# Routed expert layers: weights of all experts resident, steps of 128 slots, TensorE's steps written out

### What is the reference?

```python
# third layer: 8 experts, inner size 352, gated
topk_w, topk_i = jax.lax.top_k(softmax(x @ gate_w.T), 2)      # weights renormalised
for e in range(8):
    w_e = jnp.sum(jnp.where(topk_i == e, topk_w, 0.0), axis=-1)
    gated = silu(x @ w_gate[e]) * (x @ w_up[e])
    out = out + w_e[:, None] * (gated @ w_down[e])
# fourth layer: 16 routed experts, inner size 256, and 2 shared ones for every token
rt_mid = gelu(einsum('th,ehd->ted', xt, Wrt_up))
routed_out = einsum('ted,edh->th', rt_mid * gate[:, :, None], Wrt_down)
```

### What was edited?

The split weights of all experts of a layer stay in SBUF (16 experts of the last, 8 of the third): each is loaded and split once, in the first `n_exp` steps, through a few staging buffers. Every expert now has at least one step, so that step s never needs an expert above s. A step has 128 slots: 39 steps in the third layer, 47 in the last. The gathered rows are the stationary operand of the up matmuls and the weights move, so the middle comes out with slots on partitions and TensorE transposes it. On TensorE all steps are written out, waits are on constants, and each step reads its expert's number into a register, which then stands in the addresses of its up and down matmuls. The other engines keep a loop behind the filling steps. To make room, the split context is copied to HBM in the first layer and read back before the last attention, and the routing tiles have one column a step instead of two.

```diff
-SLOTS = 256
+SLOTS = 128
...
+        c.link(v.tensor_scalar(self.need[:], self.need[:], -ROUND, 1.0, ALU.add, ALU.max))
...
+    NPC = n_up + 1
+    PIECE = max(KD * inner, NC * D)
+    NST, NBK = (3, 4) if gated else (5, 5)
+    TAIL = 3
...
+        up16 = [sb(f"up16{h}", [P, n_exp, n_up, KD, inner], F16) for h in "hl"]
+        dn16 = [sb(f"dn16{h}", [P, n_exp, NC, D], F16) for h in "hl"]
+        stage = sb("stage", [P, NST, PIECE])
+        back = stage[:].rearrange("p s f -> p (s f)")[:, 0:NBK * 2 * D].rearrange("p (b j d) -> p b j d", j=2, d=D)
+        cur, g = sb("cur", [P, 2], I32), sb("g", [P, 2, D])
+        y16 = [sb(f"y16{h}", [P, 2, KD, P], F16) for h in "hl"]
+        mid = sb("mid", [P, 2, NC * P])
+        mid16 = [sb(f"mid16{h}", [P, 2, NC, P], F16) for h in "hl"]
+        o32 = sb("o32", [P, 2, D])
+        pT, pM = ps("yT", [P, KD, P]), ps("midT", [P, NC, P])
+        pu = [ps(f"pu{i}", [P, n_up, 512]) for i in range(2)]
+        po = [ps(f"po{i}", [P, D]) for i in range(2)]
...
+            for s in range(n_exp):
+                step(s, s % 2)
+            with engine.Fori(n_exp // 2, (NS - TAIL) // 2) as i:
+                step(i * 2, 0)
+                step(i * 2 + 1, 1)
+            for s in range((NS - TAIL) // 2 * 2, NS):
+                step(s, s % 2)
...
+            def load(e, i):
+                q = e * NPC + i
+                if q >= NST:
+                    sp.wait_ge(w_ready, pieces_split(q - NST))
+                if i < n_up:
+                    src = [w_up[i][first_expert + e].rearrange("(k p) i -> p k i", p=P)]
+                else:
+                    src = [w_down[first_expert + e, 0:full * P, :].rearrange("(c p) n -> p c n", p=P)]
+                    src += [w_down[first_expert + e, full * P:inner, :]] if rest else []
+                for a, b in zip(staged(e, i), src):
+                    sp.dma_start(a, b).then_inc(w_in[q % NST], 16)
...
+            def step(s, w):
+                if filling(s) and s + 2 < n_exp:
+                    load(s + 2, 0)
+                if from_step(s, 2):
+                    store(s - 2, w)
+                if filling(s) and s + 2 < n_exp:
+                    for i in range(1, NPC):
+                        load(s + 2, i)
...
+            def expert_of(s):
+                return pe.value_load(step_expert[0:1, s:s + 1], min_val=0, max_val=n_exp - 1)
+
+            def rows_transposed(s, w):
+                pe.wait_ge(g_in[w], 8 * turns(s, w))
+                if from_step(s, 1):
                     pe.wait_ge(yl_done, s)
+                for k in range(KD):
+                    last = nc.tensor.transpose(pT[:, k, :], g[:, w, k * P:(k + 1) * P], env.id32[:])
+                last.then_inc(g_T, 1)
+
+            def up(s, w, e, some):
+                for i in some:
+                    a, h = passes[i]
                     for k in range(KD):
+                        for j in range(n_up):
+                            last = nc.tensor.matmul(pu[w][:, j, 0:inner], y16[a][:, w, k, :], up16[h][:, bass.ds(e, 1), j, k, :],
+                                                    start=(i == 0 and k == 0), stop=(i == 2 and k == KD - 1))
+                if some[-1] == 2:
+                    last.then_inc(up_done, 1)
+
+            def middle_transposed(s, w):
+                pe.wait_ge(mid_done, s + 1)
+                if from_step(s, 1):
+                    pe.wait_ge(lo_done, s)
+                for c in range(NC):
+                    last = nc.tensor.transpose(pM[:, c, :], mid[:, w, c * P:(c + 1) * P], env.id32[:])
+                last.then_inc(mid_T, 1)
+
+            def down(s, w, e):
+                if filling(s):
+                    pe.wait_ge(w_ready, pieces_split(s * NPC + n_up))
+                if from_step(s, 2):
+                    pe.wait_ge(o_done, s - 1)
+                pe.wait_ge(lo_done, s + 1)
+                i = 0
+                for c, n in enumerate(chunks):
+                    for a, b in passes:
+                        last = nc.tensor.matmul(po[w][:], mid16[a][0:n, w, c, :], dn16[b][0:n, bass.ds(e, 1), c, :],
+                                                start=(i == 0), stop=(i == len(passes) * NC - 1))
+                        i += 1
+                last.then_inc(dn_done, 1)
+
+            if rest:
+                pe.wait_ge(padded, 1)
+            rows_transposed(0, 0)
+            e, before = expert_of(0), None
+            for s in range(NS):
+                w = s % 2
+                if s + 1 < NS:
+                    rows_transposed(s + 1, 1 - w)
+                if filling(s):
+                    pe.wait_ge(w_ready, pieces_split(s * NPC + n_up - 1))
                 pe.wait_ge(yl_done, s + 1)
+                if s >= 2:
+                    pe.wait_ge(mid_done, s - 1)
+                up(s, w, e, (0,))
+                if s:
+                    middle_transposed(s - 1, 1 - w)
+                up(s, w, e, (1, 2))
+                if s:
+                    down(s - 1, 1 - w, before)
+                if s + 1 < NS:
+                    e, before = expert_of(s + 1), e
+            middle_transposed(NS - 1, w)
+            down(NS - 1, w, e)
...
+            def weights_high(e, some):
+                for i in some:
+                    q = e * NPC + i
+                    act.wait_ge(w_in[q % NST], arrivals(q))
+                    for a, b in zip(of_piece(e, i, up16[0] if i < n_up else dn16[0]), staged(e, i)):
+                        nc.scalar.activation(a, b, ACT.Copy, scale=SW).then_inc(w_hi, 1)
+
+            def first_half(s, w):
+                act.wait_ge(up_done, s + 1)
+                if from_step(s, 2):
+                    act.wait_ge(mid_T, s - 1)
                 if gated:
+                    nc.scalar.activation(mid[:, w, 0:inner], pu[w][:, 0, 0:inner], ACT.Silu, scale=s_up).then_inc(sil_done, 1)
                 else:
+                    nc.scalar.activation(mid[:, w, 0:inner], pu[w][:, 0, 0:inner], ACT.Gelu, scale=s_up).then_inc(mid_done, 1)
+
+            def middle_high(s, w):
+                act.wait_ge(mid_T, s + 1)
+                if from_step(s, 2):
+                    act.wait_ge(dn_done, s - 1)
+                nc.scalar.activation(mid16[0][:, w, :, :], pM[:], ACT.Copy, scale=smid).then_inc(hi_done, 1)
 
             def results(s, w):
                 act.wait_ge(stored[w], 8 * turns(s, w))
+                act.wait_ge(dn_done, s + 1)
+                nc.scalar.activation(o32[:, w, :], po[w][:], ACT.Copy).then_inc(o_done, 1)
+            def step(s, w):
+                more = filling(s) and s + 1 < n_exp
+                if from_step(s, 2):
+                    results(s - 2, w)
+                if before_end(s, 1):
+                    y_high(s + 1, 1 - w)
+                if from_step(s, 1):
+                    middle_high(s - 1, 1 - w)
+                if more:
+                    weights_high(s + 1, (0,))
+                first_half(s, w)
+                if more:
+                    weights_high(s + 1, range(1, NPC))
...
+            def weights_low(e, some):
+                for i in some:
+                    q = e * NPC + i
+                    tiles = (up16 if i < n_up else dn16)
+                    dve.wait_ge(w_hi, pieces_split(q))
+                    for a, b, c in zip(of_piece(e, i, tiles[1]), staged(e, i), of_piece(e, i, tiles[0])):
+                        nc.vector.scalar_tensor_tensor(out=a, in0=b, scalar=SW, in1=c, op0=ALU.mult, op1=ALU.subtract
+                                                       ).then_inc(w_ready, 1)
+
+            def second_half(s, w):
+                dve.wait_ge(sil_done, s + 1)
+                half = mid[:, w, 0:inner]
+                nc.vector.scalar_tensor_tensor(out=half, in0=pu[w][:, 1, 0:inner], scalar=s_up, in1=half, op0=ALU.mult,
+                                               op1=ALU.mult).then_inc(mid_done, 1)
+
+            def middle_low(s, w):
+                dve.wait_ge(hi_done, s + 1)
+                nc.vector.scalar_tensor_tensor(out=mid16[1][:, w, :, :], in0=pM[:], scalar=smid, in1=mid16[0][:, w, :, :],
+                                               op0=ALU.mult, op1=ALU.subtract).then_inc(lo_done, 1)
+
+            def step(s, w):
+                more = filling(s) and s + 1 < n_exp
+                if before_end(s, 1):
+                    y_low(s + 1, 1 - w)
+                if from_step(s, 1):
+                    middle_low(s - 1, 1 - w)
+                if more:
+                    weights_low(s + 1, (0,))
                 if gated:
+                    second_half(s, w)
+                if more:
+                    weights_low(s + 1, range(1, NPC))
...
+                    a, c = tile[:, :, b * S:(b + 1) * S], kept[:, :, b * S:(b + 1) * S]
+                    if rope:
+                        sp.dma_start(a, c).then_inc(w["ctx_in"][b], 16)
+                    else:
+                        sp.dma_start(c, a).then_inc(ctx_out, 16)
```

(118 more changed lines are left out.)

182 lines of the change are left out of this document (48 added, 134 removed).

### What did one profiled run look like?

How to read it: one execution, slowest core, us unless ns; L and a number is a source line. 1 busy time by engine, 2 the same in 40 slices (tenths; PEclk the granted TensorE clock), 3 DMA queues, 4 the chain that set the end, 5 groups by cost and what they waited for, 6 DMA issues and landing times. The chain is left out here.

```text
span 3181.2 us, 40940 instructions
## 1 busy us (share of the span) xinstructions
PE 2462.9 (77%) x14030; PEld 1173.9 (37%) x14030; DVE 2189.4 (69%) x3435; ACT 1618.2 (51%) x2246; POOL 1120.6 (35%) x807
## 2 busy tenths in 40 slices
PE   2987998899969935676675599937888889797992
PEld 1541332444434301222223477724512222344661
DVE  6656775445456898999996666655588888446664
ACT  2553554154332755555542355535557777433773
POOL 5675766011001235666662222135541000002444
PEclk9987999899979957898896799968989999998996
DMA  3632220220000000000001577743622100313997
GB/s 127 197 152 76 84 84 28 96 86 1 1 4 12 1 0 1 0 0 0 0 0 54 185 241 242 236 132 123 225 103 81 54 15 15 107 41 124 318 298 237
DMA packets 161700, 300.72 MB, mean 95 GB/s; under 512 B 33539, under 2 KB 79375, under 8 KB 159622
## 3 DMA queue, kind: packets, MB, share of 16 engines
q1 hardware_dynamic: 138646, 219.23, 19.8%
q0 software_dynamic: 22896, 79.44, 8.4%
HBM read 206.08 MB, written 92.27 MB: 94 GB/s over the span
## 5 line engine op out<-in xcount | busy, mean ns | idle before, releaser
L1831 DVE TENSOR_REDUCE ac_nmax<-ac_M 128x1 f32<-128x512 f32 (+1 forms) x768 | 492.0, 677 | 93.3 <-PE ac_M L1664 88.9
L1813 ACT ACTIVATE ac_PT<-ac_S 128x1024 f32<-128x1024 f32 x384 | 388.3, 1021 | 205.7 <-PE ac_S L1691 171.2
L3404 POOL TENSOR_TENSOR sc_hc<-sc_h,sc_cs 128x1024 f32<-128x1024 f32 x128 | 300.6, 2355 | 157.1 <-DVE sc_h L3519 101.5
L3519 DVE TENSOR_TENSOR_SCAN sc_h<-sc_dA,sc_dB 128x1024 f32<-128x1024 f32 x128 | 292.1, 2282 | 12.3 <-ACT sc_dA L3485 12.3
L3439 PE MATMUL sc_y<-sc_hc,ident 128*128 128x512 f32 x512 | 257.6, 630 | 18.1 <-DVE x_res L3535 15.8
L3485 ACT ACTIVATE sc_dA<-ss_delta,sc_A 128x511 f32<-128x511 f32 x256 | 166.0, 682 | 29.5 <-DVE sc_h L3519 28.7
L3417 PE MATMUL sc_b<-ss_bc,sc_sel 128*128 128x512 f16 x128 | 54.6, 426 | 152.2 <-DVE sc_dB L3511 120.6
L3490 ACT ACTIVATE sc_cs<-sc_c 128x512 f32<-128x512 f32 x128 | 76.2, 596 | 184.0 <-POOL sc_hc L3404 181.0
L3511 DVE TENSOR_TENSOR sc_dB<-ss_du,sc_b 128x1024 f32<-128x1024 f32 x128 | 156.1, 1220 | 17.7 <-PE sc_b L3417 7.1
L730 DVE SCALAR_TENSOR_TENSOR mo_up16l<-mo_up,mo_up16h 128x1408 f16<-128x1408 f32 (+1 forms) x77 | 112.6, 1464 | 70.4 <-ACT mo_up16h L670 70.3
L1664 PE MATMUL ac_M<-KT,QT 64*128 64x512 f16 (+1 forms) x384 | 135.8, 429 | 31.9 <-DVE ac_nmax L1831 17.2
(11 more groups left out here) (607 smaller groups left out, 6044.9 us busy)
## 6 DMA issues: line engine op xcount, KB each, us to landing
keys_t<-ap_kto SPq DMA_DIRECT2D x32, 512.0 KB, 2.7
queries_t<-ap_qto SPq DMA_DIRECT2D x32, 512.0 KB, 2.7
mo_up<-in_w_gate SPq DMA_DIRECT2D x23, 704.0 KB, 5.2
mo_up<-in_w_up SPq DMA_DIRECT2D x23, 704.0 KB, 6.6
mo_up<-in_exp_up SPq DMA_DIRECT2D x31, 512.0 KB
mo_dn<-in_exp_down SPq DMA_DIRECT2D x31, 512.0 KB
slot_results_last<-mo_o SPq DMA_DIRECT2D x31, 512.0 KB
mo_dn<-in_w_down SPq DMA_DIRECT2D x23, 512.0 KB
```

Source lines behind the costliest of these rows:

```text
L1813: nc.scalar.activation(PT[:, n % PTB, :, :], psS[:, 2 * (n % 2):2 * (n % 2) + 2, :], ACT.Exp, scale=SCALE / (SQK * SQK)).then_inc(exp_done, 1)
L1831: last = v.tensor_reduce(out[:, :, 0], sc[:, 0:MAIN], AX.X, ALU.max)
L3404: nc.gpsimd.tensor_tensor(hc[:, m % RC, :, :], h[:, m % RH, :, :], cs[:, m % 2, :].unsqueeze(1).to_broadcast([P, W, S]), ALU.mult).then_in ...
L3519: nc.vector.tensor_tensor_scan(h[:, m % RH, :, :].rearrange("p c s -> p (c s)"), dA[:, m % 2, :, :].rearrange("p c s -> p (c s)"), dB[:, m ...
```

### How long did it take before?

| | before |
|---|---|
| median of 3 runs | 3178.24 us (3177.23 to 3179.23) |
| profiled execution, its own time | 3182.9 us |
| span in the profile | 3181.2 us |
| granted TensorE clock, mean | 0.902 |
| PE busy | 2462.9 us (77%) |
| VectorE busy | 2189.4 us (69%) |
| ScalarE busy | 1618.2 us (51%) |
| GpSimd busy | 1120.6 us (35%) |
| transfers | 300.72 MB, mean 95 GB/s |
| third layer's routed steps | about 1771 to 2098 us |
| last layer's routed steps | about 2903 to 3128 us |

### What was expected?

TensorE was taken to bound the gated stage; transfers, ScalarE and TensorE shared the ungated. Floors gave 105 us, less 20 and 28 for filling and 38 for losses, leaving 20; 35 was taken: 3143 us, 3070 to 3215.

### Faster or slower?

The edit saved 1.5% of the run time.

| | before | after |
|---|---|---|
| median of 4 runs | 3177.73 us (3176.68 to 3179.23) | 3129.32 us (3127.18 to 3134.62) |
| ratio, 95% interval | | 0.985 (0.9833 to 0.9867) |
| span in the profile | 3181.2 us | 3132.9 us |
| PE busy | 2462.9 us | 2397.8 us |
| transfers | 300.72 MB | 245.60 MB |

A forecast was written before the change was run, and what follows sets the result against it.

The forecast's parts named there:

- The gain of 35 us: Whole kernel: 35 us taken instead of the 20 left by the terms, floors being called firm and losses generously counted.
- the prediction's 7.1: Old ungated step: 6.2 us, 7.1 with its waits, to fall to 3.4 us.
- TensorE's floor: New steps by matmul and transpose starts: gated 6.4 us, 250 for 39; ungated 3.4 us, 160 for 47.
- The old gated step: Gated stage before: matmul and transpose starts sum to 12.8 us a step, 294 for 23.
- The loss of 0.4 to 0.5 us in each of 86 steps: TensorE, both stages: expert reads holding its sequencer and the middle's chain outlasting covering up matmuls, 38 us in all.
- Filling: Expert loads at 291 to 306 GB/s: about 9 us a gated step, 5.2 ungated; 20 and 28 us over floors.
- The bare sum: Both stages: 105 us of floor gain, less filling's 20 and 28 and losses of 38, leaves 20 us.
- The strongest way to slower: Register-addressed matmuls start 0.25 us apart; steps 9.2 and 5.3 us, kernel about 3240 us; slower in general 0.23.
- Context copies and routing: Outside the routed steps: routing and the end combination stay as they are, context copies lie in the shadow.

### Why was the prediction right, and which of its terms were not?

In what follows a routed stage is gated (third layer, 8 experts) or ungated (last layer, 16 experts), and its filling is the first 8 or 16 steps, in which the experts' weights are loaded and split.

**Outcome.** 3143 us was forecast, 3070 to 3215, with 0.72 for faster; 3129.32 was measured, against 3177.73 before. The direction and the range held. The gain of 35 us was too small by 13, because the gated stage was mis-sized. The terms were worse than their sum: several were off by more than 10 us and partly offset each other.

**The main cause is the padding that went away.** Steps of 128 slots cut the slots computed from 23 x 256 = 5888 to 39 x 128 = 4992 and from 7936 to 6016. With the new organisation and the old number of slots (46 and 62 steps of 128) the kernel took 3241.71 us, 1.0189 of before: by the ratios to before, the 22 steps left out are worth 108 us, and all else in the change costs 60 together, 50 of them in the ungated stage. In the gated layer a slot became somewhat cheaper behind the filling (6.29 us for 128, against 13.36 for 256 before); in the ungated one it became dearer (4.11 for 128 against 6.6 for 256, the mean of the old steps; the prediction's 7.1 is the stretch of 220 us over 31 and holds the stage's start and end).

**What lets the steps be small is the new organisation, and residency is a part of it.** The old organisation with 128-slot steps, each loading and splitting its expert, took 3371.22 us. Its gated step took 11.6 us with the transfers at 0.68 of their time: by its waits the order of the splits on ScalarE and VectorE held it (TensorE waited 98.2 us in 400 for the split of the up weights), not the transfers. How much of this is residency was not isolated. The new kernel's own filling steps, which load and split an expert too, give an estimate: the last six of the gated ones took 53.5 us at full clock, 8.9 each, and the ungated ones 4.26. If all steps kept that pace, about half of the way from 11.6 to 6.29 us would be residency's and the rest the new order of work; in the ungated layer, from 5.38 to 4.11, nearly all would be the order's.

**TensorE's floor: right.** The prediction counted starts of matmuls, 6.4 us for a gated step and 3.4 for an ungated one. Measured were 6.29 us in every gated step behind the filling but the first (7.25), with TensorE busy 190 of 190 us, and 3.3 us of own work in an ungated step. The missing 0.1 is the transposes: they were priced at 0.13 us, the length of a group of eight divided by eight, where by starts they come at 0.109. The Trainium skill, "TensorE: Matmul & The Clock Gate", section "Wait — 56ns, not 53.3ns?", puts the spacing of warm matmuls at columns over 2.4 GHz and about 2.5 ns; the trace agrees, with 0.149 us for 352 columns and 0.215 for 512.

**The old gated step: mis-sized.** It was taken as its matmuls' starts, 12.8 us, 294 for 23 steps. It took 13.36: in each step the third chunk of up matmuls started 0.7 us late, behind VectorE's product of the middle. This is 13 us of the gain that the sum did not have, and that the new order of work removed.

**The loss of 0.4 to 0.5 us in each of 86 steps, for the expert's read and the chain through the middle's split: wrong in its place.** Gated steps lost nothing: with constant experts they still took 6.29 us, and TensorE had no idle time in them, so the queued matmuls cover both. Ungated steps lost 0.8 us, 4.11 against 3.3. Of that 0.30 is the register's (3.81 us a step without it) and 0.15 is the order of the rows' and the middle's low half on VectorE (about 3.96 with it turned). These were taken off one at a time; if they add, 0.35 is left. The trace puts it to the middle's chain (transpose, high half, low half: 1.6 us, covered by 1.1 us of up matmuls and transposes), but no run took the chain away. Over the 3.4 us of the forecast, 47 steps lost some 33 us, against 38 forecast for all 86. That the sums are near is luck: all of it lies in one stage.

**Filling: too cheap in one stage, too dear in the other.** Forecast were 20 us over the floor for eight gated steps, by transfer rate. They took 80.3 us, 30 over 8 x 6.29, and 75.4 to 77.3 in four kernels with the same transfers, weight splits and matmuls. Leaving out the transfers from the third expert on still gave 69.8 us, 7.65 a step from the third step on, for the split on ScalarE and VectorE. The first two steps took 9.1 and 14.7 us with the granted clock at 0.60 and 0.77: TensorE waited 2.65 and 5.25 us for the splits of the first two experts' up weights, and eight matmuls of 352 columns then took 2.32 us in place of 1.19, the clock's lower level of 1.2 GHz. The sum had no term for the clock. Forecast were 5.2 us an ungated filling step, at 306 GB/s; the transfers ran at 325 GB/s over the sixteen steps (338 over 64 us of them) and a step took 4.26 (2879.96 to 2948.20), which is 14 us over the floor of 3.4 and not 28. Of the 14, 11 are the loss of 0.7 that every ungated step has; without the later transfers a step took 4.14. The Trainium skill, "DMA: Bandwidth & Descriptors", section "Specifications", names a limit of about 358 GB/s for a core's HBM; 338 at a share of 0.96 lies just below it.

**What the sum left out.** The bare sum was a gain of some 20 us, raised to 35 for caution's sake; 48.4 were measured. In the gated stage its terms gave 294 - 250 - 20 - 17 = 7 us, and 33.4 were measured: 13 for the old steps' wait, 17 that steps were charged for nothing, 5 for a floor of 245 in place of 250, and 2 at the stage's start and end, less 10 for the filling. In the ungated stage the terms gave 220 - 160 - 28 - 21 = 11 us, and 12.4 were measured. That is luck: filling and losses were charged 14 us too much, the old stage took 5 more than the 220 it was set at, and the new one needed 18 us at its start and end that the 160 left out. Another 2.5 us lie outside the stages.

**The strongest way to slower did not come.** It had register arithmetic hold each matmul back to 0.25 us; they start 0.149 us apart. Context copies and routing moved nothing that shows, as forecast (804.7 and 804.8 us between the stages).

**Open.** With ScalarE's copy of the results put later the kernel took 3148.02 us, 19 more than after. The gap behind the down matmuls, where the register is read, grew from 0.38 to 0.55 us. Store and gather of rows took longer to land in it (3.7 and 4.1 us in place of 2.0 and 3.5), but that one of them meets the read is a guess and was not tried.

### What carries over to other kernels?

When work is padded to steps per group, price the padding first: here halving the step removed 15 and 24% of the slots and paid for everything else, but only in an organisation with a small cost per step; in the old one the same steps made the kernel 6% slower. Count an engine's floor by starts, for the old kernel too, and compare it with the period that the trace shows: 13.36 us against 12.6 was a wait that the change removed. Then ask of each step what covers a side chain: the same chain and register read were free in a step of 6.29 us and cost a fifth of one of 4.11. Before an order on an engine is blamed, look at when its input was ready: of two reorderings here one took 0.15 us off a step and the other put 0.26 on.

### What was not expected of the hardware?

- A register in the address of a moving operand cost no pace: 0.149 us a matmul of 352 columns, and a period of 6.29 us with and without registers. Where TensorE had run dry on a wait, registers cost 0.30 us a step: 0.17 behind the last matmul before the read, and 0.11 at the first down matmul behind its wait.
- That gap is not constant: it was 0.38 us between matmuls in the changed kernel and 0.55, at times over 0.9, when only ScalarE's copy and the store behind it were moved.
- The transfers reached 338 GB/s over 64 us with gathers, stores and loads mixed, where the kernel before held 291 over its ungated stage.
- The gated filling took 80.3 and 77.3 us in two kernels that do not differ there. In the first TensorE stood still for 3.30 us behind a transfer, the granted clock was 0.73 over that step of 12.49 us, and its first eight matmuls of 352 columns started 0.29 us apart in place of 0.149 (1.2 GHz in place of 2.4). A wait of 3 us for data thus cost more than its length.
